# Layer-norm rows spread by full-height products from a zeroed tile, with one more warm-up product on each side of the first turn

## The chip, the cores and the metric

The kernel runs on all 8 cores of one Trainium2 chip. Each core gets 16 of the 128 graphs and works alone. The metric is device time in microseconds of the slowest core; the median of three timed runs of the kernel before is 311.32 us (311.12 to 311.38).

## The reference

One transformer layer over 128 graphs of 64 nodes, width 512, 8 heads, fp32. Attention is masked by the graph's adjacency. The parts that matter here are the first lines, a layer norm with a gain row and a bias row, followed by the Q, K and V products:

```python
def _layernorm(x, g, b, eps=1e-05):
    mu = jnp.mean(x, axis=-1, keepdims=True)
    var = jnp.var(x, axis=-1, keepdims=True)
    return (x - mu) * jax.lax.rsqrt(var + eps) * g + b
nx = _layernorm(x, ln1_g, ln1_b)
q = (nx @ Wq + bq).reshape(B, S, HEADS, HEAD_DIM)
k = (nx @ Wk + bk).reshape(B, S, HEADS, HEAD_DIM)
v = (nx @ Wv + bv).reshape(B, S, HEADS, HEAD_DIM)
...
x = x + out
nx = _layernorm(x, ln2_g, ln2_b)
mlp = jax.nn.gelu(nx @ W1 + b1, approximate=False) @ W2 + b2
return x + mlp
```

The gain of the first norm is drawn around 1 and its bias around 0, 512 numbers each.

## The kernel before

A core holds 1024 tokens as eight blocks of 128 (`rows`), in two tiles of four. A block is normalised, turned (transposed on TensorE by four products with the identity `ident`), split into a high and a low fp32r part (`zT_hi`, `zT_lo`), and multiplied by weights that are split the same way. Each product is the sum of three: high by high, low by high, high by low. All five engines run a list that is written out by hand, in order; semaphores join them.

The head of the program is what the change touches.

- SyncE's queue issues the loads of x, Wv, Wq and Wk. ScalarE's queue issues two small loads, the gain row and the bias row of the first norm, into partitions 0 and 32 of the tile `ln1_rows` (L491, L492).
- GpSimd fills the constants: `ident`, `neg_half`, and `ones`, a 128x128 tile of ones (L334 to L338). Then it raises variances to the power -0.5 (`norm_power`, `rstd`) and cuts low parts of weights (`cut_lo`), in one queue.
- TensorE waits for the constants, then issues `WARM_UP[0]` = 4 products of `ident` with itself, the spread, 3 more such products, the turn of block 0, 2 more, and the V products of the first tile (`first_v`, L854). After those come the Q products (L800 to L802). An fp32 product, like the warm-ups, the spread and the turns, shows in the trace as two passes where it is no transpose.
- The spread (`spread_ln1`, L962) brings the two rows to all 128 partitions: a product of one row of `ones` with one row of `ln1_rows`, for the gain in row 0 into `ps_g`, for the bias in row 32 into `ps_b`. `ps_g` and `ps_b` are the two banks called `ps_o`, so the trace shows that name.
- VectorE takes the statistics of block 0 (L595 to L602), centres it and multiplies by `ps_g` (`centre`, L614), which waits for the spread on its first call, and multiplies by `rstd` and adds `ps_b` (`normalise`, L624). It goes on block by block, with the low parts `lo_zT` (L630) and one weight cut (L635) in between.
- ScalarE cuts the high parts of the weights (`cut_hi`, L427) and writes `zT_hi` (`out_zT`, L437).

The trace writes `ln_rows` for `ln1_rows` and `ln_g`, `ln_b` for the two vectors in memory.

Of the kernel before, what the change touches and what calls it, by code (L numbers as in the profile page):

```python
# [26 lines left out]
P = 128  # L27
GRAPHS, NODES, DIM, FF, HEADS = 128 // NCORES, 64, 512, 2048, 8
# [13 lines left out]
QK_DONE = [ORDER[i].index(UNITS - 1) + 1 for i in range(TILES)]  # L42
HIDDEN0 = TILES * UNITS
STASH = 8
WARM_UP = (4, 3, 2)
RING = 8
EPS = 1e-5
NEG = -1.0e9
# [6 lines left out]
def build_program():  # L55
# [26 lines left out]
    with ctx:  # L82
# [3 lines left out]
        def sem(name):  # L86
            return ctx.enter_context(nc.semaphore(name))
# [21 lines left out]
        def at(name, slot, shape, dt=FP32):  # L109
            return nc.alloc_sbuf_tensor_at(name, shape, dt, offset=base + slot * CHUNK)  # L110
# [22 lines left out]
        probsT = at("probsT", 87, [P, HP, P])  # L133
        mask = at("mask", 88, [P, GRAPHS, NODES])
        z_next = at("z_next", 98, [P, SL, DIM])
        ln1_rows = at("ln1_rows", 92, [64, DIM])
        ones = at("ones", 93, [P, P])
        oT_hi, oT_lo = at("oT_hi", 90, [P, HP, P], F32R), at("oT_lo", 91, [P, HP, P], F32R)


# [23 lines left out]


        consts_set = sem("consts_set")
        ln1_loaded = [sem("ln1_g_loaded"), sem("ln1_b_loaded")]
        ln1_spread = sem("ln1_spread")
        ln2_loaded = [sem("ln2_g_loaded"), sem("ln2_b_loaded")]
# [56 lines left out]
        def weight_chunk(k):  # L226

            if k < 4 * KC:
                parts = (wv, wq, wk, wo)[k // KC]
                loaded = (wv_loaded + wq_loaded + wk_loaded + [wo_loaded] * KC)[k]  # L230
            elif k < 4 * KC + FC:
                parts, loaded = w1[k // KC - 4], w1_loaded[k // KC - 4]
            else:
                c = k - 4 * KC - FC
                return [t[:, :] for t in w2[c]], w2_loaded[c]
            return [t[:, k % KC, :] for t in parts], loaded
# [95 lines left out]
        @block.gpsimd  # L332
        def _(pool):
            pool.memset(ident[:, :], 0.0).then_inc(consts_set, 1)  # L334
            pool.memset(neg_half[:, :], -0.5).then_inc(consts_set, 1)
            pool.memset(ones[:, :], 1.0).then_inc(consts_set, 1)
            pool.wait_ge(consts_set, 3)
            pool.affine_select(out=ident[:, :], in_=ident[:, :], compare_op=ALU.not_equal, fill=1.0, base=0,  # L338
                               pattern=[[-1, P]], channel_multiplier=1).then_inc(consts_set, 1)

            def norm_power(m):

                pool.wait_ge(vareps_ready, m + 1)
                pool.tensor_tensor(rstd[:, m, :], var_eps[:, m, :], neg_half[:, :], ALU.pow).then_inc(rstd_ready, 1)  # L344

            def cut_lo(k):

                (hi, lo, raw), _ = weight_chunk(k)
                pool.wait_ge(w_hi_ready, k + 1)
                pool.tensor_tensor(lo, raw, hi.bitcast(FP32), ALU.subtract).then_inc(w_ready_pool, 1)  # L350

            def add_bv(n):

                i, t = n // SL, n % SL
                pool.wait_ge(unit_out, UNITS * i + ORDER[i].index(t) + 1)
                pool.tensor_tensor(v[i][:, t, :], v[i][:, t, :], bv_row[:, :], ALU.add).then_inc(v_ready, 1)

            def add_bo(n):

                pool.wait_ge(z_ready, n + 1)  # L360
                pool.tensor_tensor(rows[:, n, :], rows[:, n, :], bo_row[:, :], ALU.add).then_inc(bo_added, 1)

            def add_b2(n):

                pool.wait_ge(z_ready, SUBS + n + 1)
                pool.tensor_tensor(rows[:, n, :], rows[:, n, :], b2_row[:, :], ALU.add).then_inc(b2_added, 1)

            norm_power(0)
            cut_lo(V_CHUNK)
            norm_power(1)  # L370
            cut_lo(V_CHUNK + 1)
            cut_lo(V_CHUNK + 2)
            norm_power(2)
            norm_power(3)
            cut_lo(Q_CHUNK)
            cut_lo(Q_CHUNK + 1)
            cut_lo(Q_CHUNK + 2)
            norm_power(4)
            cut_lo(K_CHUNK)
            norm_power(5)  # L380
            cut_lo(K_CHUNK + 1)
            cut_lo(K_CHUNK + 2)
            cut_lo(K_CHUNK + 3)
            norm_power(6)
            norm_power(7)
            pool.wait_ge(bv_loaded, 16)
            for t in range(SL):
                add_bv(t)
            for c in range(KC):
                cut_lo(O_CHUNK + c)  # L390
            pool.wait_ge(bo_loaded, 16)
            for n in range(SUBS):
                add_bo(n)
            for t in range(SL - 1):
                add_bv(SL + t)
            norm_power(SUBS)
            norm_power(SUBS + 1)
            norm_power(SUBS + 2)
            norm_power(SUBS + 3)
            cut_lo(W1_CHUNK)  # L400
            cut_lo(W1_CHUNK + 1)
            cut_lo(W1_CHUNK + 2)
            cut_lo(W1_CHUNK + 3)
            add_bv(SUBS - 1)
            for k in range(W1_CHUNK + KC, W1_CHUNK + FC):
                cut_lo(k)
            pool.wait_ge(b2_loaded, 16)
            for n in range(SL):
                add_b2(n)
            cut_lo(W2_CHUNK)  # L410
            cut_lo(W2_CHUNK + 1)
            for t in range(SL):
                norm_power(SUBS + SL + t)
                cut_lo(W2_CHUNK + 2 + t)
            for c in range(2 + SL, FC):
                cut_lo(W2_CHUNK + c)
            for n in range(SL, SUBS):
                add_b2(n)
# [3 lines left out]
        def _(act):  # L422
            def cut_hi(k):

                (hi, _, raw), loaded = weight_chunk(k)
                act.wait_ge(loaded, 16)
                act.activation(hi, raw, ACT.Copy).then_inc(w_hi_ready, 1)  # L427
# [60 lines left out]
                   .then_inc(h_ready, 1)  # L488


            act.dma_start(ln1_rows[0:1, :], ln1_g.rearrange("(a n) -> a n", a=1)).then_inc(ln1_loaded[0], 16)  # L491
            act.dma_start(ln1_rows[32:33, :], ln1_b.rearrange("(a n) -> a n", a=1)).then_inc(ln1_loaded[1], 16)  # L492
            act.wait_ge(consts_set, 2)
# [94 lines left out]
        def _(dve):  # L588
            def row_stats(m):

                if m < SUBS:
                    dve.wait_ge(x_loaded[m], 16)
                else:
                    dve.wait_ge(x1_ready, m - SUBS + 1)
                dve.bn_stats(stats[:, m, :], rows[:, m % SUBS, :]).then_inc(stats_ready, 1)  # L595
# [102 lines left out]
                dve.tensor_tensor(rows[:, n, :], ps_acc[n % SL], rows[:, n, :], ALU.add).then_inc(out_ready, 1)  # L698


            dve.wait_ge(consts_set, 4)
            row_stats(0)
            mean_and_variance(0)
            row_stats(1)
# [92 lines left out]
        def _(pe):  # L797
# [60 lines left out]
            def turn(m):  # L858

                pe.wait_ge(z_ready, m + 1)  # L860
                if m >= SUBS:
                    pe.wait_ge(zT_ready, m if m < SUBS + SL else max(SUBS + SL, m - 1))
                elif m >= 2:
                    pe.wait_ge(zT_ready, m - 1)
                if m == SUBS + SL + 1:
                    pe.wait_ge(x1_ready, SUBS)
                for c in range(KC):
                    ins = pe.transpose(turned(m)[:, c, :], normed(m)[:, c * P:(c + 1) * P], ident[:, :])
                ins.then_inc(zT_done, 1)
# [86 lines left out]

            def spread_ln1():

                for r, ps in ((0, ps_g), (1, ps_b)):
                    pe.wait_ge(ln1_loaded[r], 16)  # L960
                    at_row = slice(32 * r, 32 * r + 1)
                    ins = pe.matmul(ps[:, :], ones[at_row, :], ln1_rows[at_row, :], start=True, stop=True)  # L962
                ins.then_inc(ln1_spread, 1)

            def warm_up(products):

                for _ in range(products):
                    pe.matmul(ps_unit[0][:, 0:P], ident[:, :], ident[:, :], start=True, stop=True)


            pe.wait_ge(consts_set, 4)
            warm_up(WARM_UP[0])
            spread_ln1()
            warm_up(WARM_UP[1])
            turn(0)
            warm_up(WARM_UP[2])
            for t, turn_next_at in enumerate((6, 6, 6, None)):
# [82 lines left out]
```

## Time and profile before

| | before |
|---|---|
| median of the timed runs | 311.32 us |
| profiled execution, its own time | 310.26 us |
| span of its slowest core | 308.7 us (cores: 306.7 to 308.7) |
| TensorE busy | 299.6 us (97%) |
| VectorE, ScalarE, GpSimd busy | 145.7, 93.0, 106.6 us |
| moved by DMA | 18.57 MB, mean 60 GB/s |

The timeline of an engine lists its instructions in order of time, neighbours of one kind merged into one row: start, how long the group was busy, engine, line, operation, output and inputs, how many, and in brackets how long the engine stood idle just before and what released it. A merged row of TensorE counts passes. The column of the granted clock is in shares of full speed.

### The profile page before, as it was taken

Reading aid. Unit: us, or ns where it says so; the run is one execution under the profiler, and the core shown is the slowest. Engines: PE = TensorE matmul, PEld = TensorE weight load, DVE = VectorE, ACT = ScalarE, POOL = GpSimd, SP = SyncE. Lnnn points to the kernel's source line nnn. Section 1 sums busy time; section 2 is a strip of 40 time slices with the busy share of each in tenths; the row PEclk is TensorE's granted clock in tenths of the full one; section 3 lists DMA queues with packets and bytes.
Section 4 is the critical chain, followed back from the end, with each engine's and each line's share of the span. In section 5 each row is a group of like instructions: output and inputs, shape, how many; then the busy total and the mean of one; then the engine's idle time right before and its main releaser. Section 6 shows DMA issues by size and latency. Waiting matters only on the chain.

```text
span 308.7 us, 5062 instructions; the slowest of 8 cores (306.7 to 308.7 us)
## 1 busy us (share of the span) xinstructions
PE 299.6 (97%) x1782; PEld 243.2 (79%) x1782; DVE 145.7 (47%) x244; ACT 93.0 (30%) x163; POOL 106.6 (35%) x94
## 2 busy tenths in 40 slices
PE   7999999999999999999999999999999999999993
PEld 4777888878886787777888888888888888888882
DVE  3867712467665646663697425453522212121123
ACT  2355254233335246555931131210010010101100
POOL 1618785961101736696399124500000000000000
PEclk9999999999999999999999999999999999999999
DMA  6999600000500590052550000000210000000003
GB/s 170 310 273 182 107 1 2 0 2 2 137 2 0 105 315 28 2 128 63 131 159 0 0 2 1 0 1 2 86 51 2 0 0 0 2 0 0 2 0 138
DMA packets 10014, 18.57 MB, mean 60 GB/s; under 512 B 1026, under 2 KB 1154, under 8 KB 9988
## 3 DMA queue, kind: packets, MB, share of 16 engines
q1 hardware_dynamic: 9984, 18.23, 22.4%
q8 instruction: 15, 0.25, 0.3%
q14 instruction: 11, 0.09, 0.1%
q10 hardware_dynamic: 4, 0.00, 0.0%
HBM read 16.14 MB, written 2.10 MB: 59 GB/s over the span
## 4 chain that ended last, share of the span: by engine, by line
PE 92%; DMA 2%; issue 2%; POOL 1%; SPq 1%; ACT 1%; DVE 0%; ACTq 0%; DVEq 0%; POOLq 0%
PE ps_unit L800 16%; PE ps_unit L802 15%; PE ps_unit L801 15%; PE ps_o L802 5%; PE ps_o L800 5%; PE ps_o L801 5%; PE ps_x L800 3%; PE ps_s L882 3%; PE ps_unit L854 3%; PE ps_x L802 2%; PE ps_x L801 2%; PE ps_s L802 2%; PE ps_s L801 2%; PE ps_s L800 2%; PE ps_pT L800 2%; PE ps_pT L802 2%
## 5 line engine op out<-in xcount | busy, mean ns | idle before, releaser
L689 DVE CAST h_hi<-h 128x512 fp32r<-128x512 f32 x32 | 16.4, 514 | 86.1 <-PE ps_o L802 86.0
L350 POOL TENSOR_TENSOR w_lo<-w_raw,w_hi 128x512 fp32r<-128x512 f32 x32 | 43.3, 1375 | 27.9 <-ACT w_hi L427 27.9
L800 PE MATMUL ps_unit<-yT_lo,w_hi 128*128 128x512 f32 x128 | 50.5, 394 | 0.1
L801 PE MATMUL ps_unit<-yT_hi,w_hi 128*128 128x512 f32 x128 | 49.9, 390 | 0.0
L802 PE MATMUL ps_unit<-yT_hi,w_lo 128*128 128x512 f32 x128 | 49.9, 390 | 0.0
L487 ACT ACTIVATE h<-ps_unit,cols_sb 128x512 f32<-128x512 f32 x24 | 16.5, 687 | 110.3 <-PE ps_unit L802 105.6
L344 POOL TENSOR_TENSOR rstd<-var_eps,neg_half 128x1 f32<-128x1 f32 x16 | 11.4, 716 | 51.1 <-DVE var_eps L602 51.0
L800 PEld LDWEIGHTS ps_unit<-yT_lo,w_hi 128*128 128x128 f32 x128 | 24.0, 188 | 5.3 <-issue 0.2
L802 PEld LDWEIGHTS ps_unit<-yT_hi,w_lo 128*128 128x128 f32 x128 | 24.0, 188 | 5.1
L801 PEld LDWEIGHTS ps_unit<-yT_hi,w_hi 128*128 128x128 f32 x128 | 24.0, 188 | 4.9
L691 DVE TENSOR_TENSOR h_lo<-h,h_hi 128x512 fp32r<-128x512 f32 x32 | 24.9, 777 | 3.3
L800 PE MATMUL ps_o<-w_lo,h_hi 128*128 128x512 f32 x64 | 24.9, 390 | 0.0
L802 PE MATMUL ps_o<-w_hi,h_lo 128*128 128x512 f32 x64 | 24.9, 389 | 0.0
L801 PE MATMUL ps_o<-w_hi,h_hi 128*128 128x512 f32 x64 | 24.9, 389 | 0.0
L427 ACT ACTIVATE w_hi<-w_raw 128x512 fp32r<-128x512 f32 x32 | 18.7, 621 | 0.0
L800 PEld LDWEIGHTS ps_o<-w_lo,h_hi 128*128 128x128 f32 x64 | 12.0, 188 | 2.5
L802 PEld LDWEIGHTS ps_o<-w_hi,h_lo 128*128 128x128 f32 x64 | 12.0, 188 | 2.5
L801 PEld LDWEIGHTS ps_o<-w_hi,h_hi 128*128 128x128 f32 x64 | 12.0, 188 | 2.5
L800 PE MATMUL ps_x<-wo_lo,oT_hi 128*128 128x512 f32 x32 | 13.0, 408 | 1.0 <-DVE oT_lo L667 0.9
L800 PE MATMUL ps_unit<-zT_lo,wk_hi 128*128 128x512 f32 x32 | 13.3, 415 | 0.0
L800 PE MATMUL ps_unit<-zT_lo,wq_hi 128*128 128x512 f32 x32 | 12.9, 403 | 0.3 <-POOL wq_lo L350 0.3
L595 DVE BATCH_NORM_STATS2 stats<-rows 128x6 f32<-128x512 f32 x16 | 11.0, 690 | 4.2 <-DMA rows<-x 3.8
(118 smaller groups left out, 573.1 us busy)
## 6 DMA issues: line engine op xcount, KB each, us to landing
w_raw<-W SPq DMA_DIRECT2D x16, 256.0 KB, 5.0
w_raw<-W SPq DMA_DIRECT2D x4, 1024.0 KB, 7.1
rows<-x SPq DMA_DIRECT2D x8, 256.0 KB, 8.3
out<-rows SPq DMA_DIRECT2D x8, 256.0 KB, 2.3
wv_raw<-Wv SPq DMA_DIRECT2D x4, 256.0 KB, 6.0
wq_raw<-Wq SPq DMA_DIRECT2D x4, 256.0 KB, 7.6
wk_raw<-Wk SPq DMA_DIRECT2D x4, 256.0 KB, 8.4
wo_raw<-Wo SPq DMA_DIRECT2D x1, 1024.0 KB, 15.3
```

The costliest lines, as they stand in the source:

```text
L344: pool.tensor_tensor(rstd[:, m, :], var_eps[:, m, :], neg_half[:, :], ALU.pow).then_inc(rstd_ready, 1)
L350: pool.tensor_tensor(lo, raw, hi.bitcast(FP32), ALU.subtract).then_inc(w_ready_pool, 1)
L427: act.activation(hi, raw, ACT.Copy).then_inc(w_hi_ready, 1)
L487: act.activation(h[:, q % RING, :], ps_unit[q % 2][:, :], ACT.Gelu, bias=b1_col[:, q % FC:q % FC + 1])\
L595: dve.bn_stats(stats[:, m, :], rows[:, m % SUBS, :]).then_inc(stats_ready, 1)
L689: dve.tensor_copy(h_hi[:, q % 2, :], h[:, q % RING, :]).then_inc(h_hi_ready, 1)
L691: dve.tensor_tensor(h_lo[:, q % 2, :], h[:, q % RING, :], h_hi[:, q % 2, :].bitcast(FP32), ALU.subtract)\
L800: pe.matmul(ps, lhs_hi, rhs_lo, start=start, stop=False)
L801: pe.matmul(ps, lhs_hi, rhs_hi, start=False, stop=False)
L802: return pe.matmul(ps, lhs_lo, rhs_hi, start=False, stop=stop)
L854: ins = pe.matmul(ps_unit[t % 2][:, :], (zT_hi, zT_lo)[lhs][0][:, c, own], wv[rhs][:, c, :], start=k == 0, stop=k == len(products) - 1)
L882: ins = pe.matmul(ps_s[part, hp, g, :], qT[i][part, hp, tokens], kT[i][part, hp, tokens], start=True, stop=True)
```

## The change

`ln1_rows` becomes a tile of all 128 partitions, and VectorE zeroes it at the start of its list. ScalarE's queue issues the two loads only after that. `ones` and its memset on GpSimd go; a new tile `pick_row`, 128 partitions by two times 128 columns, takes its place: VectorE zeroes it and then sets partition 0 of the first half and partition 32 of the second half to one. The spread now multiplies the whole of one half of `pick_row` with the whole of `ln1_rows`, 128 rows deep, and so picks one row and copies it to all partitions. TensorE waits for both loads before either product. VectorE no longer waits for GpSimd's constants. `WARM_UP` goes from (4, 3, 2) to (4, 4, 3).

```diff
-WARM_UP = (4, 3, 2)
+WARM_UP = (4, 4, 3)
...
-        ln1_rows = at("ln1_rows", 92, [64, DIM])
-        ones = at("ones", 93, [P, P])
+        ln1_rows = at("ln1_rows", 92, [P, DIM])
+        pick_row = at("pick_row", 93, [P, 2, P])
...
-            pool.memset(ones[:, :], 1.0).then_inc(consts_set, 1)
-            pool.wait_ge(consts_set, 3)
+            pool.wait_ge(consts_set, 2)
...
+            act.wait_ge(rows_zeroed, 1)
             act.dma_start(ln1_rows[0:1, :], ln1_g.rearrange("(a n) -> a n", a=1)).then_inc(ln1_loaded[0], 16)
             act.dma_start(ln1_rows[32:33, :], ln1_b.rearrange("(a n) -> a n", a=1)).then_inc(ln1_loaded[1], 16)
...
-            dve.wait_ge(consts_set, 4)
+            dve.memset(ln1_rows[:, :], 0.0).then_inc(rows_zeroed, 1)
+            dve.memset(pick_row[:, :, :], 0.0).then_inc(pick_zeroed, 1)
+            dve.wait_ge(pick_zeroed, 1)
+            for r in range(2):
+                dve.memset(pick_row[32 * r:32 * r + 1, r, :], 1.0).then_inc(pick_set, 1)
...
+                pe.wait_ge(pick_set, 2)
+                for r in range(2):
+                    pe.wait_ge(ln1_loaded[r], 16)
                 for r, ps in ((0, ps_g), (1, ps_b)):
-                    pe.wait_ge(ln1_loaded[r], 16)
-                    at_row = slice(32 * r, 32 * r + 1)
-                    ins = pe.matmul(ps[:, :], ones[at_row, :], ln1_rows[at_row, :], start=True, stop=True)
+                    ins = pe.matmul(ps[:, :], pick_row[:, r, :], ln1_rows[:, :], start=True, stop=True)
...
-            pe.wait_ge(consts_set, 4)
+            pe.wait_ge(consts_set, 3)
```

How the head of two engines' lists stands. TensorE from its start, before (`ps_unit<-ident` are warm-ups, `ps_o` the spread, `ps_zT<-ident,z` a turn):

```order
L968 MATMUL ps_unit<-ident 128x128 x4
L962 MATMUL ps_o<-ln_rows,ones 128x512 x2
L968 MATMUL ps_unit<-ident 128x128 x3
L868 MATMUL ps_zT<-ident,z 128x128 x4
L968 MATMUL ps_unit<-ident 128x128 x2
L854 MATMUL ps_unit<-wv_hi,zT_hi 128x512 x4
```

And after:

```order
L976 MATMUL ps_unit<-ident 128x128 x4
L970 MATMUL ps_o<-ln_rows,pick_row 128x512 x2
L976 MATMUL ps_unit<-ident 128x128 x4
L875 MATMUL ps_zT<-ident,z 128x128 x4
L976 MATMUL ps_unit<-ident 128x128 x3
L861 MATMUL ps_unit<-wv_hi,zT_hi 128x512 x4
```

The order is the same; two of the groups of warm-ups are longer by one product and the spread has another operand. VectorE from its start, before (`stats`, `moments`, `var_eps` are the statistics of a block, `z` its centred and normalised rows):

```order
L595 BN_STATS stats<-rows 128x6
L600 BN_AGGR moments<-stats 128x2
L602 TENSOR_SCALAR var_eps<-moments 128x1
L595 BN_STATS stats<-rows 128x6
L614 SCALAR_TENSOR_TENSOR z<-rows,moments,ps_o 128x512
```

And after:

```order
L704 MEMSET ln_rows 128x512
L705 MEMSET pick_row 128x256
L708 MEMSET pick_row 1x128 x2
L598 BN_STATS stats<-rows 128x6
L603 BN_AGGR moments<-stats 128x2
L605 TENSOR_SCALAR var_eps<-moments 128x1
L598 BN_STATS stats<-rows 128x6
L617 SCALAR_TENSOR_TENSOR z<-rows,moments,ps_o 128x512
```

Four memsets now stand ahead of the first statistics; the rest of VectorE's list is unmoved.

## Rows read from the trace of the kernel before

**Rows 1.** The page: its first line, and one of its costliest groups.

```profile
span 308.7 us, 5062 instructions; the slowest of 8 cores (306.7 to 308.7 us)
...
L689 DVE CAST h_hi<-h 128x512 fp32r<-128x512 f32 x32 | 16.4, 514 | 86.1 <-PE ps_o L802 86.0
```

**Rows 2.** Busy time by stretch, core 5: PE, PEld, DVE, ACT, POOL, granted clock.

```profile
26.00:300.00 274.00, 272.45 (x1676) 222.43 (x1675) 127.39 (x212) 82.23 (x145) 96.00 (x77) 1.00 0.16 40
```

**Rows 3.** Timeline of TensorE on core 5, 1.5 to 30 us.

```profile
2.07 2.05 PE L968 MATMUL ps_unit<-ident 128*128 128x128 f32 x8 [2.07 <-POOL ident L338]
4.05 2.08 PE L962 MATMUL ps_o<-ln_rows,ones 1*128 1x512 f32 x4
6.05 1.65 PE L968 MATMUL ps_unit<-ident 128*128 128x128 f32 x6
8.06 1.09 PE L868 MATMUL ps_zT<-ident,z 128*128 128x128 f32 x4 [0.36 <-DVE z L624]
...
10.42 2.04 PE L854 MATMUL ps_unit<-wv_hi,zT_hi 128*128 128x512 f32 x4 [0.41 <-ACT zT_hi L437]
...
14.56 1.07 PE L854 MATMUL ps_unit<-wv_lo,zT_hi 128*128 128x512 f32 x4
...
24.79 0.39 PE L800 MATMUL ps_unit<-zT_lo,wq_hi 128*128 128x512 f32 x1
```

**Rows 4.** Timeline of TensorE on core 0, 1.5 to 30 us.

```profile
10.47 1.17 PE L854 MATMUL ps_unit<-wv_hi,zT_hi 128*128 128x512 f32 x4 [0.51 <-ACT zT_hi L437]
...
24.05 0.39 PE L800 MATMUL ps_unit<-zT_lo,wq_hi 128*128 128x512 f32 x1
```

**Rows 5.** Timeline of VectorE on core 5, 3 to 32 us.

```profile
3.83 0.69 DVE L595 BATCH_NORM_STATS2 stats<-rows 128x6 f32<-128x512 f32 x1 [3.83 <-DMA rows<-x]
...
6.25 0.75 DVE L614 SCALAR_TENSOR_TENSOR z<-rows,moments,ps_o 128x512 f32<-128x512 f32 x1 [0.54 <-PE ps_o L962]
7.17 0.75 DVE L624 SCALAR_TENSOR_TENSOR z<-z,rstd,ps_o 128x512 f32<-128x512 f32 x1 [0.17 <-DVE z L614]
...
9.54 0.75 DVE L624 SCALAR_TENSOR_TENSOR z<-z,rstd,ps_o 128x512 f32<-128x512 f32 x1 [0.57 <-POOL rstd L344]
...
14.97 0.69 DVE L630 TENSOR_TENSOR zT_lo<-ps_x,zT_hi 128x512 fp32r<-128x512 f32 x1 [0.58 <-ACT zT_hi L437]
...
18.63 0.69 DVE L630 TENSOR_TENSOR zT_lo<-ps_zT,zT_hi 128x512 fp32r<-128x512 f32 x1 [0.40 <-issue]
```

**Rows 6.** Timeline of VectorE on core 0, 3 to 32 us.

```profile
14.43 0.68 DVE L630 TENSOR_TENSOR zT_lo<-ps_x,zT_hi 128x512 fp32r<-128x512 f32 x1
...
17.85 0.69 DVE L630 TENSOR_TENSOR zT_lo<-ps_zT,zT_hi 128x512 fp32r<-128x512 f32 x1 [0.17 <-issue]
```

**Rows 7.** Timeline of TensorE on core 2, 10 to 26 us.

```profile
14.04 1.20 PE L854 MATMUL ps_unit<-wv_hi,zT_lo 128*128 128x512 f32 x2
...
25.41 0.39 PE L800 MATMUL ps_unit<-zT_lo,wq_hi 128*128 128x512 f32 x1
```

**Rows 8.** Timeline of all engines on core 5, 0 to 14 us (ACTq: ScalarE's DMA issues).

```profile
1.06 0.47 ACTq L491 DMA_DIRECT2D ln_rows<-ln_g  x1
...
1.23 0.20 POOL L336 MEMSET ones<- 128x128 f32 x1
1.56 0.22 ACTq L492 DMA_DIRECT2D ln_rows<-ln_b  x1
...
6.88 0.63 ACT L427 ACTIVATE wv_hi<-wv_raw 128x512 fp32r<-128x512 f32 x1 [3.52 <-DMA wv_raw<-Wv]
...
7.66 1.27 POOL L350 TENSOR_TENSOR wv_lo<-wv_raw,wv_hi 128x512 fp32r<-128x512 f32 x1 [1.89 <-ACT wv_hi L427]
```

**Rows 9.** Timeline of TensorE on core 7, 1.5 to 17 us.

```profile
4.06 2.32 PE L962 MATMUL ps_o<-ln_rows,ones 1*128 1x512 f32 x4
```

**Rows 10.** The tile of the two rows, core 5: ns min/median/max, first and last start.

```profile
L962 PE MATMUL ps_o<-ln_rows,ones x4: 1056/1136/1217, 4.0 to 5.1; 1*128 1x512 f32 x4
```

**Rows 11.** The first warm-ups by their tile, core 5, 2 to 4 us.

```profile
L968 PE MATMUL ps_unit<-ident x8: 421/421/552, 2.1 to 3.7; 128*128 128x128 f32 x8
```

More of the change, by code:

```diff
@@ L166, in build_program @@
         consts_set = sem("consts_set")
+        rows_zeroed = sem("rows_zeroed")
+        pick_zeroed = sem("pick_zeroed")
+        pick_set = sem("pick_set")
         ln1_loaded = [sem("ln1_g_loaded"), sem("ln1_b_loaded")]
```

## The prediction

> **What bounds the kernel now.** I read the spans of the cores first, then the busy time between the first 26 us and the end, then the timeline of those 26 us engine by engine. The spans run from 306.7 to 308.7 us; the slowest is core 5 [rows 1]. Between 26 and 300 us its TensorE is busy 272.45 of 274.00 us [rows 2]. So nothing that the change touches can act there: it works in the first 26 us, and whatever moves the first Q product (24.79 us on core 5, [rows 3]) moves the end with it.
>
> In those 26 us two things decide. The first is TensorE's clock. The granted clock is printed as 1.00 [rows 2], and from the start on too, yet the passes themselves show two levels: on core 5 the four 512-column passes that begin at 10.42 us take 2.04 us, the four of the same size at 14.56 us take 1.07 us [rows 3]. That is 1.2 GHz and then 2.4 GHz. On core 0 the same four begin at 10.47 us and already take 1.17 us [rows 4]. So core 0 rose before its first V product, and core 5 only around 14 us. What did the engine do before? On core 5 it had issued products without a real pause from 2.07 to 7.7 us (eight warm-up passes, four spread passes, six warm-up passes) and was still at the lower level in the turn at 8.06 us and after it: 5.6 us of seeming work did not raise it, and the spread passes in the middle use one row of the array [rows 3]. That is the reading on which the change can earn anything: one-row passes count for little.
>
> The second is VectorE. From the centring of block 0 (6.25 us) to the last normalising of this stretch it is almost never idle: on core 5 it waits 0.57 us for rstd, 0.58 us for zT_hi and 0.40 us more ahead of 18.63 us, besides a hand-over of 0.17 us [rows 5]. On core 0, with the early clock, the second of these waits is absent and the third is 0.17 us [rows 6]. Core 0 reaches the first Q product at 24.05 us [rows 4], core 5 at 24.79 us, and core 2, whose passes still go slowly at 14.04 us, at 25.41 us [rows 7]. So about four microseconds of late clock cost 0.7 us between cores 0 and 5, since VectorE is the next limit right behind it.
>
> **The change part by part.** *The loads wait for a memset.* ScalarE's queue issued the two rows at 1.06 and 1.56 us [rows 8]. Now it first waits for VectorE to zero 128x512. The trace has no memset on VectorE; the nearest rows are its 128x512 cast, 514 ns [rows 1], and GpSimd's memset of 128 columns, 0.20 us [rows 8]. With the release I take 0.6 us, nearest to the cast, which has the same engine and size; bounds 0.2 and 0.8 (four times GpSimd's). What stands behind that wait on ScalarE's queue is the second load, the table load and the probe; its first cut comes at 6.88 us after 3.52 us of waiting [rows 8], so these are covered. The loads are not: on core 5 the spread found its rows there at 4.05 us, and on core 7 its passes took 2.32 us against 2.08 [rows 9], so there the second row came at about 4.3 us, 2.5 us after its issue. Shifted by 0.6 us the second row comes between 4.05 (still covered) and 5.0 us, and both products now wait for both rows. I take 4.5 us for the start of the spread: **+0.45 us**, bounds 0 and 0.95.
>
> *The spread itself.* This is the large term. Before, the four passes of the two products (two for each) start between 4.0 and 5.1 us and last 1.1 us each [rows 10], yet the group takes 2.08 us in all: 4.5 us of passes in 2.08 us, so they go two and two side by side, one product in row 0, the other in row 32. At full height they cannot, since each takes all rows. They will go one behind another as the warm-up passes do, eight of which start between 2.1 and 3.7 us, 0.23 us for 128 columns [rows 11]; a pass of 512 columns is then 0.9 us and four are 3.6 us in place of 2.0 (4.05 to 6.05 us). **+1.6 us** at 1.2 GHz. The bounds are +1.4 (no pause between passes) and +2.0 (each as long as a pair was); at 2.4 GHz throughout it would be 1.8 us, a gain of 0.2 us. The Trainium skill, page "TensorE: Matmul & The Clock Gate", section "Part 3: Packing small matmuls — row/col tiling", speaks against this edit: products in different groups of 32 rows run at once, and one of 32 rows takes as long as one of 128. By that rule the spread would double, 2.0 us more; the trace agrees on the pairing and leaves the size to the run.
>
> *VectorE's four memsets* (0.6 us, some 0.3 us, and two of about 0.15 us) end near 2.4 us. VectorE has nothing to do before x lands at 3.83 us [rows 5]: no cost, and TensorE wants the picking rows only after 4 us. GpSimd loses the memset ahead of the identity: at most 0.1 us earlier, and nothing later hangs on it.
>
> *Fourth warm-up product ahead of the turn:* two passes, 0.45 us. Before, the six passes ended at 7.70 us and TensorE stood 0.36 us until z came [rows 3]; z comes some 1.9 us after the spread (0.75 + 0.17 + 0.75 us of VectorE and the hand-overs), and eight passes take 1.9 us. They fill the gap: 0 to 0.05 us. *Third product behind the turn:* 0.45 us at the lower clock, 0.2 us at the upper. TensorE stood 0.41 us there on core 5 for zT_hi [rows 3]; up to 0.2 us could show where the clock is still low. I take 0.
>
> *The sum on core 5.* Centring of block 0 moves from 6.25 to 8.3 us (+2.05). Three waits of VectorE then shrink: the 0.57 us for rstd, since GpSimd's first cut (7.66 us, 1.27 us long, [rows 8]) is over by then; the 0.58 us for zT_hi, if the clock is up when the first V product runs; and 0.23 of the 0.40 us, as on core 0. 2.05 - 1.38 = **+0.7 us**: first Q product at 25.5 us. That the clock is up then, I take from core 0: there the warm-ups and the turn from 6.05 to 10 us were all that came between the one-row passes and the rise; now full-height work begins by 4.5 us and goes on beyond 10 us on every core. With its bounds the sum runs from 0 to +1.6.
>
> The profiled execution took 310.26 us (span 308.7), so +0.7 gives 311.0 in its own measure. The median shown is 311.32, 1.06 above it, and the profile cannot say why. If that is a fixed offset, the median becomes 312.0. If the timed runs had a core with core 2's late rise and core 5's longer ending, the head moves only from 25.41 to 25.5 us there and the median becomes 311.4. I take 311.6, nearer the second: the cores rise late by differing amounts, and the slowest of eight is what counts.
>
> **The rivals.** *A, faster: the clock rises inside the spread on every core.* If full-height work counts from 2.07 us on and the short wait ahead of the spread does no harm, passes go at half their length from, say, 6.1 us: two passes and more at half of 0.9 us, 1.0 us off the sum, and every late core is levelled with the early ones: 310.6. For it: no core rose during one-row work. Against: cores rise at very different moments after the same work (before 10.5 us on core 0, past 14 us on core 2), and the slowest decides. It decides from a rise before about 6.3 us on all eight.
> *B, slower: the second row lands late.* Its issue now falls among the loads of x and Wv. A spread that starts at 5.1 us or later costs another 0.6 us: 312.2, and the idle time ahead of it can put the rise off as well.
> *C, the change does not do what it says:* passes of zeros with one filled row count no more than one-row passes. Then the rise stays where it was relative to the V products, two waits of 0.8 us come back and the first V passes go slowly, some 0.4 us: 312.8.
>
> **How the numbers follow.** A measurement of this kernel tells about 0.2%, 0.6 us, from no change: faster is under 310.7, slower over 311.9. Forecast (spread at 1.2 GHz from about 4.5 us, clock up for the V products): 0.50, of it 0.37 same and 0.13 slower. A 0.20: 0.16 faster, 0.04 same. B 0.18: 0.04 same, 0.14 slower. C 0.12: 0.02 same, 0.10 slower. Together faster 0.16, same 0.47, slower 0.37. The range, 310.6 to 312.4, takes in A's time and B's and leaves out C and the outer ends of the unknown costs.
>
> **What would show it.** Spread passes at 0.9 us one behind another from about 4.5 us; centring of block 0 near 8.3 us; four V passes in 1.1 us from the first on every core; no VectorE wait for rstd or zT_hi; the first Q product near 25.5 us on all cores within half a microsecond. A first Q product before 24.8 us on the slowest core means A; a spread that starts after 5.1 us means B; first V passes at 2 us for four mean C. I am wrong at the root if the passes run side by side again, or if VectorE no longer decides between 8 and 20 us.

## The result, and the profile after

| | before | after |
|---|---|---|
| median of the timed runs, taken side by side | 311.35 us (311.12 to 311.48) | 315.86 us (314.34 to 315.95) |
| ratio to before | 1 | 1.0129 [1.0093, 1.0165] |
| profiled execution, its own time | 310.26 us | 315.76 us |
| spans of the cores | 306.7 to 308.7 us | 310.4 to 314.2 us |
| TensorE, first Q product on the eight cores | 23.48 to 25.41 us | 26.46 to 28.71 us |
| from there to TensorE's last instruction | 278.7 to 278.9 us | 280.0 to 280.3 us |

The changed kernel is 4.5 us slower by the medians, outside the range of the prediction. One of its four executions took 352.5 us at a lower granted clock (0.82 on its slowest core); it counts in the median and is left out of the range and of the ratio, which by itself stands for 4.0 us.

The last two lines of the table say where the time goes: 3.30 us are lost in the head (the slowest core there, 2 before and 0 now, goes from 25.41 to 28.71 us) and 1.25 us in the rest (278.83 to 280.08 us on these two), which was to be untouched. 3.30 + 1.25 = 4.55 us. The profiled executions are 5.5 us apart: 3.72 us in the head of core 6 against core 5 before, 1.29 us in the rest, and 0.49 us behind TensorE's last instruction.

The page's first line and the group that [rows 1] shows of before:

```profile
span 314.2 us, 5075 instructions; the slowest of 8 cores (310.4 to 314.2 us)
...
L692 DVE CAST h_hi<-h 128x512 fp32r<-128x512 f32 x32 | 16.4, 513 | 86.1 <-PE ps_o L809 86.1
```

Busy time by stretch of the slowest core, 6, with the columns of [rows 2]:

```profile
26.00:300.00 274.00, 271.15 (x1670) 221.25 (x1669) 128.70 (x213) 84.19 (x149) 99.69 (x79) 1.00 0.16 40
```

TensorE is busy 1.30 us less in the same 274 us than before (272.45 on core 5, [rows 2]). This row alone contradicts "nothing that the change touches can act there".

**The head.** TensorE's timeline on core 6, which answers to [rows 3]:

```profile
1.95 2.05 PE L976 MATMUL ps_unit<-ident 128*128 128x128 f32 x8 [1.95 <-POOL ident L340]
7.27 3.75 PE L970 MATMUL ps_o<-ln_rows,pick_row 128*128 128x512 f32 x4 [3.27 <-DMA ln_rows<-ln_b]
10.81 1.16 PE L976 MATMUL ps_unit<-ident 128*128 128x128 f32 x8
12.95 0.63 PE L875 MATMUL ps_zT<-ident,z 128*128 128x128 f32 x4 [0.98 <-DVE z L627]
...
14.53 1.16 PE L861 MATMUL ps_unit<-wv_hi,zT_hi 128*128 128x512 f32 x4 [0.28 <-ACT zT_hi L439]
...
28.51 0.39 PE L807 MATMUL ps_unit<-zT_lo,wq_hi 128*128 128x512 f32 x1
```

The spread starts at 7.27 instead of 4.05 us: TensorE stands 3.27 us until the bias row lands. On the eight cores it starts between 5.41 and 7.47 us. Once it runs it does what was forecast: four passes in 3.75 us, 0.9 us each, one behind another. The eight warm-up passes behind it take 1.16 us where those at the start take 2.05, and the first four V passes 1.16 us, so the upper level of the clock is reached by about 11 us.

All engines at the start of core 6 (ACTq and SPq are the issues of ScalarE's and SyncE's queues); it answers to [rows 8]:

```profile
1.07 0.86 SPq L272 DMA_DIRECT2D rows<-x  x2
...
1.25 0.48 DVE L704 MEMSET ln_rows<- 128x512 f32 x1 [1.25 <-PEq L56]
...
1.82 0.50 ACTq L494 DMA_DIRECT2D ln_rows<-ln_g  x1
...
1.98 1.85 SPq L275 DMA_DIRECT2D wv_raw<-Wv  x4
2.16 0.41 DVE L708 MEMSET pick_row<- 1x128 f32 x2 [0.15 <-DVE pick_row L705]
2.35 0.21 ACTq L495 DMA_DIRECT2D ln_rows<-ln_b  x1
...
4.38 0.69 DVE L598 BATCH_NORM_STATS2 stats<-rows 128x6 f32<-128x512 f32 x1 [1.81 <-DMA rows<-x]
```

The memset takes 0.48 us and the issues move by 0.76 and 0.79 us, from 1.06 and 1.56 us [rows 8]. By the trace's record of completed loads the bias row, which landed at 3.76 us on core 5 before, now lands at 7.13 us: an issue 0.8 us later, a landing 3.4 us later. Two loads of x and the first of Wv are now issued ahead of it.

VectorE on core 6, which answers to [rows 5]:

```profile
11.14 0.75 DVE L617 SCALAR_TENSOR_TENSOR z<-rows,moments,ps_o 128x512 f32<-128x512 f32 x1 [4.87 <-PE ps_o L970]
12.06 0.75 DVE L627 SCALAR_TENSOR_TENSOR z<-z,rstd,ps_o 128x512 f32<-128x512 f32 x1 [0.17 <-DVE z L617]
...
14.03 0.75 DVE L627 SCALAR_TENSOR_TENSOR z<-z,rstd,ps_o 128x512 f32<-128x512 f32 x1 [0.17 <-DVE z L617]
...
18.73 0.69 DVE L633 TENSOR_TENSOR zT_lo<-ps_x,zT_hi 128x512 fp32r<-128x512 f32 x1
...
21.66 0.75 DVE L617 SCALAR_TENSOR_TENSOR z<-rows,moments,ps_o 128x512 f32<-128x512 f32 x1 [0.44 <-issue]
```

The waits for rstd (0.57 us before) and zT_hi (0.58 us) are gone. The third, 0.40 us ahead of 18.63 us before, has only moved: VectorE now stands 0.44 us ahead of 21.66 us. From the centring of block 0 to the first Q product it takes 28.51 - 11.14 = 17.37 us, before 24.79 - 6.25 = 18.54 us.

**Block 7 of the attention.** The second loss sits in one place, the same on all eight cores: the output projection of attention block 6, whose operand `oT_lo` VectorE makes behind the row maximum and the subtraction of block 7. All engines, core 0, before (no group ahead of the prediction shows this place):

```profile
133.23 0.69 DVE L647 TENSOR_TENSOR probs<-ps_s,mask 128x512 f32<-128x512 f32 x1 [0.77 <-PE ps_s L882]
134.02 0.69 DVE L651 TENSOR_REDUCE rowmax<-probs 128x8 f32<-128x512 f32 x1
134.81 0.74 DVE L653 TENSOR_TENSOR probs<-probs,rowmax 128x512 f32<-128x512 f32 x1
134.97 4.70 POOL L366 TENSOR_TENSOR rows<-rows,b_row 128x512 f32<-128x512 f32 x3
135.47 0.74 DVE L667 TENSOR_TENSOR oT_lo<-ps_o,oT_hi 128x256 fp32r<-128x256 f32 x2
...
136.50 0.44 PE L800 MATMUL ps_x<-wo_lo,oT_hi 128*128 128x512 f32 x1
```

And after:

```profile
137.70 0.69 DVE L650 TENSOR_TENSOR probs<-ps_s,mask 128x512 f32<-128x512 f32 x1 [0.77 <-PE ps_s L889]
...
138.85 0.69 DVE L654 TENSOR_REDUCE rowmax<-probs 128x8 f32<-128x512 f32 x1 [0.46 <-DVE probs L650]
139.61 4.23 POOL L368 TENSOR_TENSOR rows<-rows,b_row 128x512 f32<-128x512 f32 x3
139.64 1.82 DVE L656 TENSOR_TENSOR probs<-probs,rowmax 128x512 f32<-128x512 f32 x1
141.38 0.74 DVE L670 TENSOR_TENSOR oT_lo<-ps_o,oT_hi 128x256 fp32r<-128x256 f32 x2
...
142.38 0.47 PE L807 MATMUL ps_x<-wo_lo,oT_hi 128*128 128x512 f32 x1 [1.27 <-DVE oT_lo L670]
```

Two things differ. VectorE stands 0.46 us ahead of the row maximum although its operand was made by VectorE itself just before. And the subtraction takes 1.82 instead of 0.74 us: before, it began 0.16 us ahead of GpSimd's addition (134.81 against 134.97), now 0.03 us behind it (139.64 against 139.61). TensorE has the projection next and stands 1.27 us.

### The profile page after: what moved, and what is told of

It reads as the page before. It is cut to its first block, busy times and chain, and to the rows that moved or that the text cites. A ratio compares the mean times of both kernels' runs of the same rounds, so it can differ in the third digit from the quotient of the medians.

```text
span 314.2 us, 5075 instructions; the slowest of 8 cores (310.4 to 314.2 us)
## 1 busy us (share of the span) xinstructions
PE 298.9 (95%) x1786; PEld 241.6 (77%) x1786; DVE 147.3 (47%) x248; ACT 93.1 (30%) x163; POOL 106.5 (34%) x93
## 4 chain that ended last, share of the span: by engine, by line
PE 88%; DVE 4%; issue 4%; DMA 2%; POOL 1%; ACT 0%; ACTq 0%; DVEq 0%; POOLq 0%
PE ps_unit L807 15%; PE ps_unit L809 14%; PE ps_unit L808 14%; PE ps_o L809 5%; PE ps_o L807 5%; PE ps_o L808 5%; PE ps_x L807 3%; PE ps_s L889 3%; PE ps_x L809 2%; PE ps_x L808 2%; PE ps_s L809 2%; PE ps_s L807 2%; PE ps_pT L807 2%; PE ps_pT L809 2%; PE ps_s L808 2%
## 5 line engine op out<-in xcount | busy, mean ns | idle before, releaser
L807 PE MATMUL ps_s<-w_lo,h_hi 128*128 128x512 f32 x32 | 12.8, 400 | 0.0
```

The lines of the kernel that those rows point to most:

```text
L807: pe.matmul(ps, lhs_hi, rhs_lo, start=start, stop=False)
```

## The experiments

Each is told with its edit, against the kernel before or the changed one. S is the start of the spread, Q the first Q product, "the body" the time from there to TensorE's last instruction; ranges are over the eight cores. The theory behind the first runs was: the rows land late because their issue falls behind the large loads, and four serial passes behind the later row pass that on. The rivals: the full-height passes or the longer warm-ups themselves.

**The load wait alone** (on the kernel before).

```diff
-        ln1_rows = at("ln1_rows", 92, [64, DIM])
+        ln1_rows = at("ln1_rows", 92, [P, DIM])
...
+            act.wait_ge(rows_zeroed, 1)
...
+            dve.memset(ln1_rows[:, :], 0.0).then_inc(rows_zeroed, 1)
```

> The kernel before with one edit: VectorE zeroes the tile of the two rows first and ScalarE's queue waits for that, as in the changed kernel; spread of one-row products, separate waits, warm-ups 4, 3, 2. Theory 1 (the two loads, issued 0.75 us later, queue behind the loads of x and Wv): the bias row comes at 5.4 to 7.3 us as in the changed kernel, its product ends some 2 us after that in place of 6.1 us, the first Q product comes at 26 to 27 us on the slowest cores and the time is 313 to 315 us. Theory 2 (the serial full-height spread is what costs): the later issue costs what it is late, at most 0.5 us, 311.3 to 312 us. Theory 3 (TensorE's clock): no change of the kernel before but for a longer pause ahead of the spread, within 1 us of 311.35.

Measured: 312.46 us, 1.0034 [1.0014, 1.0054]. Body 278.8 us, Q 24.6 to 27.2 us. TensorE on core 2:

```profile
4.45 2.04 PE L965 MATMUL ps_o<-ln_rows,ones 1*128 1x512 f32 x2 [0.33 <-DMA ln_rows<-ln_g]
7.30 2.04 PE L965 MATMUL ps_o<-ln_rows,ones 1*128 1x512 f32 x2 [0.81 <-DMA ln_rows<-ln_b]
...
13.31 2.05 PE L857 MATMUL ps_unit<-wv_hi,zT_hi 128*128 128x512 f32 x4
```

The wait alone costs 1.1 us, less than the theory expected. On core 2 the gain's product starts 0.4 us later than before, the bias's only at 7.3 us; with one-row passes that wait for their own row, half the work is done by then. The two passes of one product take 2.04 us when they have no partner, 2.08 us was the time of all four before [rows 3]: the pairing of the prediction is real.

**Full-height products, the loads at their old time** (on the changed kernel). The rows are loaded into a tile of their own and the spread is made of ones, so gain and bias are left out.

```diff
-            act.wait_ge(rows_zeroed, 1)
-            act.dma_start(ln1_rows[0:1, :], ln1_g.rearrange("(a n) -> a n", a=1)).then_inc(ln1_loaded[0], 16)
+            act.dma_start(ln1_stage[0:1, :], ln1_g.rearrange("(a n) -> a n", a=1)).then_inc(ln1_loaded[0], 16)
...
-            dve.memset(ln1_rows[:, :], 0.0).then_inc(rows_zeroed, 1)
+            dve.memset(ln1_rows[:, :], 1.0).then_inc(rows_zeroed, 1)
...
+                pe.wait_ge(rows_zeroed, 1)
```

> The changed kernel with the loads put back to their old time: they go, without a wait, into a tile of their own, and TensorE still waits for both. The spread reads a tile that VectorE sets to ones, so the gain and the bias of the first norm are left out (both are 1). What is left of the change is the full-height spread and the warm-ups. Theory 1: spread starts at 4.0 to 4.4 us, four passes in 3.6 us, centring of block 0 at 7.8 to 8.1 us, first Q product at 25.0 to 25.3 us, time 311.0 to 311.9. Theory 2 (the serial spread costs): 313 us or more. Theory 3 (the clock): below 310.7 if the early rise is worth more than the longer spread.

Measured: 312.12 us, 1.0041 [1.0027, 1.0054]; S 3.8 to 4.3, Q 24.4 to 25.4 us, no later than before. TensorE on core 0:

```profile
3.98 3.70 PE L971 MATMUL ps_o<-ln_rows,pick_row 128*128 128x512 f32 x4
7.52 1.05 PE L977 MATMUL ps_unit<-ident 128*128 128x128 f32 x8
```

The upper clock is there at 7.5 us, and it pays for the longer spread; on four of the eight cores it rises within the spread, whose four passes then take 2.59 to 3.40 us. So the head of the change without its load wait costs nothing on the slowest core (25.41 us in both). The time is up all the same, because the body is 280.0 us: the first sign that the second loss has nothing to do with the late rows.

**The warm-ups alone** (on the kernel before): `WARM_UP` from (4, 3, 2) to (4, 4, 3).

> The kernel before with the warm-ups 4, 4, 3 alone. Theory 1 expects nothing from the loads here: spread at 4.05 us, centring at 6.25 us; the fuller work between 6 and 10.4 us can bring the rise of the clock forward on the late cores, to 9.5 to 13 us from 9.7 to 15.3 us: 310.3 to 311.3. Theory 4 (the two warm-up products cost by themselves, by holding up the turn and the first V products at the lower clock): slower by 0.3 to 0.8 us, 311.7 to 312.1.

Measured: 310.91 us, 0.9999 [0.9973, 1.0024]. The first four V passes take 1.16 or 1.17 us on three of the eight cores, 1.52 and 1.66 us on two and 2.04 or 2.05 us on three; before it was three early cores and five late ones. Core 5 is one of the early ones, so the clock can be up for the V products with one-row passes in the spread too:

```profile
6.06 2.08 PE L968 MATMUL ps_unit<-ident 128*128 128x128 f32 x8
8.07 1.08 PE L868 MATMUL ps_zT<-ident,z 128*128 128x128 f32 x4
...
10.67 1.17 PE L854 MATMUL ps_unit<-wv_hi,zT_hi 128*128 128x512 f32 x4 [0.26 <-ACT zT_hi L437]
```

Q comes at 23.9 to 25.5 us on seven cores and at 28.6 us on core 6, where ScalarE waits for Wv until 11.1 us; no run was made on that late load.

**The old warm-ups in the changed kernel**: `WARM_UP` back to (4, 3, 2).

> The changed kernel with the old warm-ups 4, 3, 2. Theory 1 (the warm-ups have nothing to do with the loss): within 0.5 us of 315.86, perhaps slower where the clock rises later. Rival (the two warm-up products hold up the turn and the first V products): 315 us or less.

Measured: 315.37 us, 1.0125 [1.0097, 1.0153], Q 27.2 to 28.7 us. The longer warm-ups neither help nor hurt, in either kernel. The first four V passes take 1.15 to 1.17 us on all eight cores, so the early clock comes with the new spread and not with the warm-ups.

**The large loads wait too** (on the changed kernel): SyncE's queue waits for the same memset before its first load of x.

```diff
+            sp.wait_ge(rows_zeroed, 1)
```

> The changed kernel, with SyncE's queue waiting for the same memset before its first load of x: all loads start 0.75 us later and stand to one another as in the kernel before. Theory 1 (the two rows are late because they fall behind x and Wv): the bias row is there at 4.6 to 5.0 us although nothing was made earlier, centring of block 0 at 8.3 to 8.8 us, first Q product at 25.7 to 26.2 us, 311.7 to 312.7 us, 3 us under the changed kernel. Rival (the row is late for a reason of its own queue, such as the wait or its descriptors): the bias row stays at 5.4 to 7.5 us and the time at 315 us or above.

Measured: 312.90 us, 1.0062 [1.0041, 1.0083]. TensorE on core 0:

```profile
4.68 3.64 PE L971 MATMUL ps_o<-ln_rows,pick_row 128*128 128x512 f32 x4 [0.70 <-DMA ln_rows<-ln_b]
...
25.78 0.39 PE L808 MATMUL ps_unit<-zT_lo,wq_hi 128*128 128x512 f32 x1
```

S is 4.54 to 5.01 us and Q 25.8 to 26.2 us. The two row loads are issued at the same late time as in the changed kernel; only their place among the loads of x and Wv is the old one. By the trace's record of completed loads the bias row lands 2.1 to 2.6 us after its issue, as it did before (2.1 to 2.6); in the changed kernel it takes 2.9 to 5.0 us. The late landing is the place behind the loads of x and Wv, not the 0.8 us.

**A zeroed tile for each row** (on the changed kernel): each product waits for its own row only.

```diff
-            act.dma_start(ln1_rows[32:33, :], ln1_b.rearrange("(a n) -> a n", a=1)).then_inc(ln1_loaded[1], 16)
+            act.wait_ge(rows_zeroed, 2)
+            act.dma_start(ln1_b_rows[32:33, :], ln1_b.rearrange("(a n) -> a n", a=1)).then_inc(ln1_loaded[1], 16)
...
+            dve.memset(ln1_b_rows[:, :], 0.0).then_inc(rows_zeroed, 1)
...
-                for r in range(2):
-                    pe.wait_ge(ln1_loaded[r], 16)
...
-                    ins = pe.matmul(ps[:, :], pick_row[:, r, :], ln1_rows[:, :], start=True, stop=True)
+                    pe.wait_ge(rows_zeroed, r + 1)
+                    pe.wait_ge(ln1_loaded[r], 16)
+                    ins = pe.matmul(ps[:, :], pick_row[:, r, :], (ln1_rows, ln1_b_rows)[r][:, :], start=True, stop=True)
```

> The changed kernel with a zeroed tile for each row, so that the gain's product waits for the gain alone and only the bias's product for the bias; all else as in the changed kernel, one more memset of 0.5 us on VectorE ahead of the bias load. Theory 1 (late rows, and a joint wait that puts all four passes behind the later one): spread starts at 4.6 to 5.5 us in place of 5.4 to 7.5, its last pass ends some 1.9 us after the bias row came, centring of block 0 comes 1.3 to 1.8 us sooner on the late cores, time 313.7 to 314.8 us. Rival (only the arrival counts, the joint wait costs nothing): 315.4 us or more.

Measured: 312.41 us, 1.0035 [1.0022, 1.0049], better than expected. TensorE on core 0:

```profile
4.60 2.05 PE L973 MATMUL ps_o<-ln_rows,pick_row 128*128 128x512 f32 x2 [0.61 <-DMA ln_rows<-ln_g]
7.11 1.77 PE L973 MATMUL ps_o<-ln_b_rows,pick_row 128*128 128x512 f32 x2 [0.47 <-DMA ln_b_rows<-ln_b]
```

The bias row is as late as ever, but the gain's product is done by then, and Q comes at 25.5 to 26.5 us. The joint wait for both rows is thus about half of the head's loss. And the body was 278.8 us, as before, which no theory of that moment had expected.

**Half-height products side by side** (on the changed kernel): the loads at their old time into a stage tile, ScalarE copies the rows into partitions 0 and 64 of the zeroed tile, and each product takes 64 rows.

```diff
+            for r in range(2):
+                at_row = slice(64 * r, 64 * r + 1)
+                act.wait_ge(ln1_loaded[r], 16)
+                act.activation(ln1_rows[at_row, :], ln1_stage[at_row, :], ACT.Copy).then_inc(rows_copied, 1)
...
-                    ins = pe.matmul(ps[:, :], pick_row[:, r, :], ln1_rows[:, :], start=True, stop=True)
+                    half = slice(64 * r, 64 * r + 64)
+                    ins = pe.matmul(ps[:, :], pick_row[half, :], ln1_rows[half, :], start=True, stop=True)
```

> Loads at their old time into a tile of their own; ScalarE, idle then, copies the two rows into partitions 0 and 64 of the zeroed tile; the spread is two products of 64 rows each, which together fill the array and can go side by side; warm-ups 4, 4, 3. Theory 1 with the pairing: spread at 4.6 to 4.9 us, 2.1 us long, centring of block 0 at 6.8 to 7.1 us, the clock up by 8.5 us as in the kernel with early rows, first Q product at 24.0 to 24.6 us on all cores, 310.3 to 311.2 us. Rival (products of 64 rows do not go side by side, or half-height passes do not raise the clock): 3.6 us of spread or a rise after 9.5 us, 311.8 us or more.

Measured: 311.94 us, 1.0013 [0.9998, 1.0029]; S 4.66 to 4.86, Q 24.3 to 25.0 us on all eight cores, body 280.1 us. The head is the expected one; the time misses it by the longer body. The same with GpSimd copying in place of ScalarE:

> As the kernel with half-height products, but GpSimd copies the two rows, as they come, ahead of its first rstd. Theory 1 with the pairing: spread at 4.3 to 4.6 us, centring at 6.5 to 6.8 us, 310.0 to 311.0 us, at most 0.3 us from the variant with ScalarE. Rival (GpSimd's queue is held up by the copies, and rstd with it): slower than that variant by 0.5 us or more.

Measured: 312.29 us, 1.0020 [1.0004, 1.0036]; Q 24.2 to 25.0 us, body 280.1 us. The pair runs in 2.08 us, here on core 0 with ScalarE's copies:

```profile
4.69 2.08 PE L976 MATMUL ps_o<-ln_rows,pick_row 64*128 64x512 f32 x4 [0.71 <-ACT ln_rows L503]
```

**What makes the body longer.** After these runs the body was 278.8 us in the kernel before and in the runs with the load wait alone, the warm-ups alone and a tile for each row, and 280.0 to 280.3 us in the changed kernel and all others. No wait, product or load in the head sorts them so; the number of VectorE's instructions does. The trace records 575, 576 and 580 of them (waits counted) where the body is short, 579 where it is long. In each of these traces VectorE also stands about 0.4 us at instructions 59, 187, 315 and 443 (counted from zero, 128 apart), whatever they are, unless a wait or a running instruction hides it. With 579 the 315th is the row maximum of block 7. Four runs put that to the test. First, the kernel before with four memsets of one column each, which nobody reads, at the start of VectorE's list, where it waits for x anyway:

```diff
+            for i in range(4):
+                dve.memset(idle[:, i:i + 1], 0.0).then_inc(idle_set, 1)
             dve.wait_ge(consts_set, 4)
```

> The kernel before with nothing changed but four one-column memsets ahead of VectorE's first wait (into columns that nobody reads), so that VectorE has 579 instructions as in the changed kernel, and no later head: VectorE waits there until 3.8 us in any case. Theory P (position): VectorE stands still for about 0.4 us at every 128th instruction of its own, whatever that is; with 579 the 315th is the row maximum of block 7, the subtraction behind it then begins after GpSimd's addition instead of before it and takes 1.8 instead of 0.75 to 0.9 us, and the stretch from the first Q product to TensorE's last instruction takes 280.0 instead of 278.8 us: 312.4 to 312.7, ratio 1.004. Rival D (a head that ends later, or a different row spread, shifts the engines against each other): no later head here, so 278.8 us and 311.2 to 311.6, ratio 1.000.

Measured: 311.71 us against 310.58 for before, measured beside it, 1.0040 [1.0020, 1.0060]; body 280.0 to 280.1 us on every core. All engines, core 5:

```profile
134.04 0.69 DVE L653 TENSOR_REDUCE rowmax<-probs 128x8 f32<-128x512 f32 x1 [0.46 <-DVE probs L649]
134.78 4.22 POOL L368 TENSOR_TENSOR rows<-rows,b_row 128x512 f32<-128x512 f32 x3
134.83 1.79 DVE L655 TENSOR_TENSOR probs<-probs,rowmax 128x512 f32<-128x512 f32 x1
...
137.54 0.47 PE L804 MATMUL ps_x<-wo_lo,oT_hi 128*128 128x512 f32 x1 [1.22 <-DVE oT_lo L669]
```

Four memsets of some 0.04 us each, long finished, cost 1.2 us at 137 us: the rows of the changed kernel again. Then five of them:

> As the run with four idle memsets, with one more (580 instructions on VectorE). Theory P: the 315th instruction is now the wait ahead of the row maximum, which runs while VectorE still works, so the standstill is hidden: 278.8 us from the first Q product to the last instruction and 311.2 to 311.6, ratio 1.000, though the kernel does more than the one with four. Rival E (more instructions on VectorE cost time as such): not below the run with four. Rival D: 311.2 to 311.6 for both.

Measured: 310.72 us, 1.0006 [0.9992, 1.0020]; body 278.7 to 278.9 us. Core 5:

```profile
134.66 0.69 DVE L653 TENSOR_REDUCE rowmax<-probs 128x8 f32<-128x512 f32 x1
135.45 0.89 DVE L655 TENSOR_TENSOR probs<-probs,rowmax 128x512 f32<-128x512 f32 x1
135.76 4.70 POOL L368 TENSOR_TENSOR rows<-rows,b_row 128x512 f32<-128x512 f32 x3
```

One idle instruction more takes the loss away, so neither the added work nor a later head made it. In the changed kernel the same, by zeroing `pick_row` in two halves:

```diff
-            dve.memset(pick_row[:, :, :], 0.0).then_inc(pick_zeroed, 1)
-            dve.wait_ge(pick_zeroed, 1)
+            for r in range(2):
+                dve.memset(pick_row[:, r, :], 0.0).then_inc(pick_zeroed, 1)
+            dve.wait_ge(pick_zeroed, 2)
```

> The changed kernel with the zeroing of the pick tile in two memsets of half the width instead of one: the same work, one more instruction on VectorE (580), ended long before the spread (rows land at 4.8 to 6.9 us). Theory P: the 1.25 us of block 7 are gone, 278.8 us from the first Q product on, and 314.2 to 314.8 (ratio 1.009 to 1.011): the head's loss stays. Rival D (the late head causes it): 280.0 us and 315.6 to 316.0, ratio 1.013 to 1.014.

Measured: 313.29 us, 1.0085 [1.0065, 1.0105]; body 278.8 to 279.0 us, S 5.4 to 6.6 and Q 26.3 to 27.7 us. The head's loss stays, the other is gone. Its VectorE on core 0 shows the standstill at instruction 187, where it costs TensorE nothing:

```profile
79.14 0.69 DVE L660 TENSOR_REDUCE rowsum<-probs 128x8 f32<-128x512 f32 x1 [0.16 <-ACT probs L459]
80.30 0.20 DVE L662 RECIPROCAL rowrec<-rowsum 128x8 f32<-128x8 f32 x1 [0.47 <-DVE rowsum L660]
```

Last, the half-height pair (ScalarE's copies) with one more memset in the same way:

> The version with rows loaded early, copied by ScalarE and spread by two half-height products side by side (311.94 before, 280.1 us from the first Q product on, first Q product at 24.3 to 25.0), with one more memset in the same way. Theory P: 278.8 us from Q on, 310.5 to 310.9, ratio 0.998 (0.997 to 0.9995), by which it would just pass the kernel before. Rival D: 311.8 to 312.1, ratio 1.001 to 1.002.

Measured: 310.68 us, 1.0001 [0.9988, 1.0014]; body 278.8 to 279.0 us, Q 24.2 to 24.7 us. The time is the expected one; the ratio is not, since before itself ran 0.86 us quicker beside it (310.58) than beside the pair (311.44). By the ratios the added memset brings 0.4 us here (1.0013 to 1.0001), though the body is 1.2 us shorter. No version beats the kernel before beyond the interval. Why the shorter body and eight heads that end within half a microsecond bring no more stays open; in this one profile the time from the start of TensorE's last instruction to the end is 4.5 to 5.6 us, before it was 4.2 to 5.1, and no run was made on that.

## Why the prediction was wrong, step by step

- **Start of the spread, +0.45 us: the term that was mis-sized.** The prediction shifted the landing of the rows by the 0.6 us of the wait: "Shifted by 0.6 us the second row comes between 4.05 (still covered) and 5.0 us". The wait was 0.76 us, near the 0.6, but the start of the spread moved to 5.4 to 7.5 us, +3.22 us on core 6. A transfer's time was carried over to a place in the queues where it doesn't hold: from issue to landing the bias row took 2.1 to 2.6 us before and takes 2.9 to 5.0 us now, and the run that holds back the large loads brings S to 4.5 to 5.0 us with the same late issue. Rival B named the mechanism ("its issue now falls among the loads of x and Wv") and was itself too small, 0.6 us instead of up to 3.0.
- **Both products wait for the later row.** The prediction noted it and gave it no term of its own; it took the landing of the second row for both, which costs little only while the first row lands close ahead. On core 6 of the changed kernel the gain row lands at 4.40 and the bias row at 7.13 us (2.39 and 3.76 us on core 5 before). Letting each product wait for its own row brings the ratio from 1.0129 to 1.0035; 1.25 us of those 2.9 us are the body's, about 1.7 us the joint wait's.
- **The spread, +1.6 us: right.** 3.57 us on core 1 and 3.75 us on core 6, at 0.9 us a pass, short of a doubling of the 2.08 us before. From the start of the spread to the centring 11.14 - 7.27 = 3.87 us, before 6.25 - 4.05 = 2.20 us: +1.67.
- **The recovery behind it, -1.38 us: right in kind.** The waits for rstd and zT_hi are gone, and 18.54 us became 17.37 us: -1.17 us. What did not come is the 0.23 us of the third wait, which the prediction put down to the clock by comparing cores 5 and 0. The 0.40 us ahead of 18.63 us [rows 5] are VectorE's instruction 59, one of the standstills counted above; the four memsets moved it to the wait ahead of 21.66 us, where it takes 0.44 us.
- **The clock for the V products: right.** Four V passes take 1.15 to 1.18 us from the first on every core, with the old warm-ups too. Rival C is out, and A as well: the spread took 3.57 us and more, where the upper level throughout would be 1.8, and the rise came at its end or behind it. A needed rows in time; with them the clock rose inside the spread on four cores of eight, not on all.
- **VectorE's memsets hidden: right for their work** (done at 2.6 us, x lands at 4.38 us), **wrong for their number**, as the next point says. **Warm-ups at nothing: right**, though not by filling the gap: at the upper clock eight passes take 1.16 us, and TensorE still stands 0.98 us ahead of the turn.
- **"Nothing that the change touches can act" behind 26 us: wrong, by 1.25 us.** That VectorE got four instructions more was read as work to be hidden, not as a shift of all that follow. The two idle-memset runs show it as the cause.

Put together on core 6 against core 5 before: +3.22 (S) + 1.67 (spread) - 1.17 (recovery) = +3.72 us, which is 28.51 - 24.79. Of the head's sum, then, one term was far off, the start of the spread (+3.22 for +0.45), and a small one, the third wait, did not come. With the rows in time the forecast would have been near: the run in which the large loads wait too, less 1.25 us for the body, gives 311.65 us (worked out, not run) against 311.6 predicted. That it comes so close is partly luck, as x and Wv are issued 0.75 us later there too.

## What to carry to other kernels

A small load on the path must be priced by what is issued ahead of it, not by its own issue time: 0.8 us behind two loads of x and one of Wv became up to 3 us, and one wait for both rows turned the later into the start of everything. And where a change leaves a loss far from its edit, count the instructions of each engine: one idle instruction more or less can tell a shifted place from a true cost, and it took 1.2 us back here.

## What the hardware showed that was not expected

- VectorE stands about 0.4 us at every 128th of its instructions (59, 187, 315, 443 and 571, counted from zero with the waits), which shows only where nothing hides it: 0.46 us ahead of the row maximum, 0.47 us ahead of the reciprocal. The Trainium skill, page "Runtime: NRT & Kernel Launch", section "Instruction fetch mechanics", lets an engine fetch its code in blocks of 256 instructions and calls the crossing mostly hidden; the standstills here are 128 apart and cost 0.4 us where they show, and there the measurement decides. That fetching code is their reason no run here shows.
- 0.2 us of order made 1.1 us of length on core 0. On all eight cores of all fourteen profiles the subtraction of block 7 took 0.74 to 0.94 us where it began 0.14 to 0.35 us ahead of GpSimd's addition, and 1.63 to 1.83 us where it began 0.01 to 0.21 us behind it. The Trainium skill, page "SBUF — State Buffer", section "Who interferes with whom", has this rule: a VectorE instruction with two inputs from SBUF and a GpSimd instruction that reads SBUF share a port, and the one that starts first holds it to its end. The rows agree, down to GpSimd's three additions, which take 4.70 us on core 0 where they lose and 4.23 us where they win.
- Two products 64 rows high run side by side, 2.08 us for four passes against 3.57 to 3.75 us at full height, and the clock rises behind them as well (1.15 to 1.25 us for the first four V passes on the eight cores, with ScalarE's copies).
